# Graph attention: edge weights and the running numbers are read by VectorE from a PSUM bank

**Profiler page.** How to read it: one execution, slowest core, us unless ns; L and a number is a source line. 1 busy time by engine, 2 the same in 40 slices (tenths; PEclk the granted TensorE clock), 3 DMA queues, 4 the chain that set the end, 5 groups by cost and what they waited for, 6 DMA issues and landing times. The chain is left out here.

```text
span 3739.7 us, 50509 instructions
## 1 busy us (share of the span) xinstructions
PE 2903.4 (78%) x13204; PEld 2175.8 (58%) x13205; DVE 1773.7 (47%) x3400; ACT 916.8 (25%) x1573; POOL 2053.5 (55%) x2019
## 2 busy tenths in 40 slices
PE   6466677888788743999924899999999987749991
PEld 4244455555565543666614677888888854525551
DVE  5466676767666681111155344444444554511114
ACT  5200000000000132322243322233322224613230
POOL 0677777777776165222204777777777710642330
PEclk9678888889998955999967999999999998679996
DMA  4555555555444134222255555555555410432226
GB/s 156 164 149 151 150 158 146 147 148 147 145 134 129 57 127 172 83 79 80 76 187 152 155 154 153 152 153 153 153 151 149 138 32 2 150 126 86 81 83 223
DMA packets 313359, 489.08 MB, mean 131 GB/s; under 512 B 55129, under 2 KB 213146, under 8 KB 312986
## 3 DMA queue, kind: packets, MB, share of 16 engines
q0 software_dynamic: 95232, 263.59, 23.6%
q1 hardware_dynamic: 205736, 208.39, 18.0%
q10 hardware_dynamic: 12244, 15.62, 1.3%
HBM read 404.97 MB, written 82.42 MB: 130 GB/s over the span
## 5 line engine op out<-in xcount | busy, mean ns | idle before, releaser
L568 POOL DMA_INDIRECT room<-h_table,src_idx x784 | 858.5, 1095 | 364.6 <-issue 237.0
L2077 POOL DMA_INDIRECT em_msg<-xn_table,src_idx x784 | 774.9, 988 | 341.1 <-issue 240.4
L1041 PE MATMUL at_ps<-room,at_member 128*128 128x264 f32 x2336 | 658.6, 434 | 75.2 <-DVE room L906 46.6
L1041 PEld LDWEIGHTS at_ps<-room,at_member 128*128 128x128 f32 x2336 | 471.5, 211 | 210.4 <-DVE room L906 78.0
L2158 PE MATMUL em_psa<-em_msg,em_member 128*128 128x256 f32 x2336 | 520.3, 379 | 1.8 <-DVE acc L2108 1.8
L2158 PEld LDWEIGHTS em_psa<-em_msg,em_member 128*128 128x128 f32 x2336 | 443.8, 190 | 62.5 <-DVE acc L2108 2.2
L2151 PE MATMUL em_pse<-em_We,em_attr_t 128*128 128x256 f32 x1552 | 374.3, 397 | 57.8 <-DVE em_msg L2102 57.7
L2102 DVE TENSOR_TENSOR em_msg<-em_pse,em_msg 128x1024 f32<-128x1024 f32 x196 | 230.8, 1219 | 323.4 <-DMA em_msg<-xn_table,src_idx 323.2
L2204 ACT ACTIVATE em_msg<-em_msg 128x1024 f32<-128x1024 f32 x196 | 207.3, 1058 | 712.1 <-DVE em_msg L2102 704.9
L2151 PEld LDWEIGHTS em_pse<-em_We,em_attr_t 128*128 128x128 f32 x1552 | 300.0, 198 | 109.4 <-DVE em_msg L2102 68.2
L1720 POOL DMA_INDIRECT y_table<-room,m0e_dest x112 | 107.4, 959 | 323.1 <-DVE room L1740 317.9
(11 more groups left out here) (374 smaller groups left out, 3577.8 us busy)
## 6 DMA issues: line engine op xcount, KB each, us to landing
at_dst_row<-dst_flat SPq DMA_DIRECT2D x98, 512.0 KB, 5.6
em_attr<-in_edge_attr_dram SPq DMA_DIRECT2D x97, 512.0 KB, 4.5
room<-x_sorted SPq DMA_DIRECT2D x57, 516.0 KB, 3.4
room<-h_table,src_idx POOLq DMA_INDIRECT x784
at_resets<-reset_flat SPq DMA_DIRECT2D x784, 8.0 KB
cn_rows<-y_table SPq DMA_DIRECT2D x7, 1792.0 KB, 10.4
em_msg<-xn_table,src_idx POOLq DMA_INDIRECT x784
m1c_rows<-y_table ACTq DMA_DIRECT2D x7, 1792.0 KB, 10.6
```

Source lines behind the costliest of these rows:

```text
L568: pool.indirect_dma_start(msg[:, s, j, :], None, mem.h_table[:, :], bass.IndirectOffsetOnAxis(ap=mem.src_idx[:, c:c + 1].bitcast(u32), axi ...
L1041: ins = nc.tensor.matmul(ps_a[:, which, 0:MSG], member[which][:, j, :], msg[:, s, c, :], start=(j == 0), stop=False)
L2077: pool.indirect_dma_start(msg[:, s, j, :], None, mem.xn_table[:, :], bass.IndirectOffsetOnAxis(ap=mem.src_idx[:, c:c + 1].bitcast(u32), ax ...
```

**Starting point.**

| | us |
|---|---|
| time, median of 3 runs (3741.74 to 3747.17) | 3742.28 |
| the profiled execution | 3741.48 |
| its span in the profile | 3739.7 |
| PE busy (share of the span) | 2903.4 (78%) |
| GpSimd (POOL) busy | 2053.5 (55%) |
| VectorE (DVE) busy | 1773.7 (47%) |
| ScalarE (ACT) busy | 916.8 (25%) |
| gathers of attention, 784 instructions | 858.5 |
| weighting of the rows, 196 instructions of 128x1024 | 237.8 |

**Computes.**

```python
def _L0_gnn_ref(x, edge_index, W, att_src, att_dst, bias):   # 8 heads of 32
    h = jnp.einsum('nf,fhd->nhd', x, W)
    a_src = jnp.sum(h * att_src, axis=-1)
    a_dst = jnp.sum(h * att_dst, axis=-1)
    e = jax.nn.leaky_relu(a_src[src] + a_dst[dst], NEG_SLOPE)
    e_max = jax.ops.segment_max(e, dst, num_segments=N)
    e_exp = jnp.exp(e - e_max[dst])
    denom = jax.ops.segment_sum(e_exp, dst, num_segments=N)
    alpha = e_exp / (denom[dst] + 1e-16)
    msg = h[src] * alpha[:, :, None]
    out = jax.ops.segment_sum(msg, dst, num_segments=N)
...
x = x + _L0_gnn_ref(_layernorm(x, axis=-1), edge_index, ...)
x = x + _L0_ffn_ref(...)      # experts, 2 of 8
x = x + _L1_gnn_ref(...)      # relu(x[src] + edge_attr @ W_edge), summed by dst, two layers, batch norm
x = x + _L1_ffn_ref(...)      # experts, 2 of 6
```

**Change tried.** The bank that held the spread scale (ps_r) now holds the weights and the running numbers (ps_w); the spread scale moves to the bank of the carries (ps_c). The running numbers are copied into PSUM once, and the marks of attention read them there. ScalarE takes the Exp of a step twice, into the slot (TensorE sums it for the denominator) and into the PSUM bank, and the weighting reads it there. The first marks of a step, and the marks of further tiles, wait until the Exp is through, since ScalarE writes the bank that they read.

```diff
--- before.py
+++ after.py
@@ -724,7 +724,7 @@
         ps_s = ctx.enter_context(nc.psum_tensor("at_pss", [P, 2, 512], fp32))
         ps_t = ctx.enter_context(nc.psum_tensor("at_pst", [P, 512], fp32))
         ps_c = ctx.enter_context(nc.psum_tensor("at_psc", [P, 512], fp32))
-        ps_r = ctx.enter_context(nc.psum_tensor("at_psr", [P, 512], fp32))
+        ps_w = ctx.enter_context(nc.psum_tensor("at_psw", [P, 512], fp32))
         made, taken = sem("made"), sem("taken")
         first_marked, first_spread = sem("first_marked"), sem("first_spread")
         more_marked, more_spread = sem("more_marked"), sem("more_spread")
@@ -743,6 +743,8 @@
         turn = ps_t[:, 0:P]
         turn_back = ps_t[:, P:2 * P]
         cross = [ps_c[0:1, w * VW:w * VW + P] for w in range(2)]
+        spread_of = ps_c[:, 2 * VW:2 * VW + HEADS]
+        weight_of, places = ps_w[:, 0:P], ps_w[:, P:2 * P]
         edge_of = [ps_c[0:1, w * VW + P:(w + 1) * VW] for w in range(2)]
         block = ctx.enter_context(nc.Block(no_gpsimd_drain=True))
 
@@ -805,10 +807,11 @@
             dve.sem_inc(more_read, 1)
             nc.vector.memset(zeros[:, :], 0.0).then_inc(made, 1)
             nc.vector.memset(bound[:, :, :], -BIG).then_inc(made, 1)
-            dve.wait_ge(made, 2)
+            nc.vector.tensor_copy(places, mem.iota_row[:, :]).then_inc(made, 1)
+            dve.wait_ge(made, 3)
 
             def mark(dst, b, t):
-                return nc.vector.scalar_tensor_tensor(dst[:, :, :], mem.iota_row[:, :].unsqueeze(1).to_broadcast([P, CB, P]),
+                return nc.vector.scalar_tensor_tensor(dst[:, :, :], places.unsqueeze(1).to_broadcast([P, CB, P]),
                                                       col(mem.neg_base, t),
                                                       cols(mem.dst_e, b * CB, CB).unsqueeze(2).to_broadcast([P, CB, P]),
                                                       op0=ALU.subtract, op1=ALU.is_equal)
@@ -897,6 +900,7 @@
 
             def mark_first(k, p, first):
                 b = 2 * k + p
+                dve.wait_ge(weighted, k + 1)
                 dve.wait_ge(first_read, b + 1)
                 mark(member[p], b, first).then_inc(first_ready, 1)
 
@@ -904,7 +908,8 @@
                 dve.wait_ge(weighted, k + 1)
                 part = msg[:, s, quarter * HC:(quarter + 1) * HC, :].rearrange("p c (h w) -> p (c h) w", w=HW)
                 nc.vector.tensor_tensor(part[:, :, 0:HD], part[:, :, 0:HD],
-                                        part[:, :, HD:HW].to_broadcast([P, HC * HEADS, HD]), ALU.mult).then_inc(msg_done, 1)
+                                        weight_of[:, quarter * HC * HEADS:(quarter + 1) * HC * HEADS].unsqueeze(2)
+                                        .to_broadcast([P, HC * HEADS, HD]), ALU.mult).then_inc(msg_done, 1)
 
             def rescale(k, pairs):
                 first, _, further = pairs
@@ -912,13 +917,15 @@
                 dve.wait_ge(first_out, 2 * k + 2)
                 dve.wait_ge(more_out, further + 1)
                 of_tile = tile_at(acc, first).rearrange("p (h w) -> p h w", w=HW)
-                nc.vector.scalar_tensor_tensor(of_tile, ps_r[:, 0:HEADS].unsqueeze(2).to_broadcast([P, HEADS, HW]), 1.0, of_tile,
+                nc.vector.scalar_tensor_tensor(of_tile, spread_of.unsqueeze(2).to_broadcast([P, HEADS, HW]), 1.0, of_tile,
                                                op0=ALU.add, op1=ALU.mult).then_inc(rescaled, 1)
 
             def mark_further(k, p, pairs):
                 first, count, further = pairs
                 with dve.If(count > 1):
                     with dve.Fori(1, count) as r:
+                        if has(1, k):
+                            dve.wait_ge(weighted, k + 2)
                         dve.wait_ge(more_read, further + r)
                         mark(member[2], 2 * k + p, tile_of(first, r)).then_inc(more_ready, 1)
 
@@ -1033,7 +1040,7 @@
             def spread_scale(k):
                 pe.wait_ge(scale_ready, k + 1)
                 pe.wait_ge(first_ready, 2 * k + 1)
-                nc.tensor.matmul(ps_r[:, 0:HEADS], member[0][0:1, 0, :], scale_1[:, :], start=True, stop=True).then_inc(scale_spread, 1)
+                nc.tensor.matmul(spread_of, member[0][0:1, 0, :], scale_1[:, :], start=True, stop=True).then_inc(scale_spread, 1)
 
             def products(which, k, s, p, half):
                 for j in range(half * HC, (half + 1) * HC):
@@ -1114,7 +1121,8 @@
 
             def weights(k, s):
                 act.wait_ge(shifted, 2 * k + 2)
-                nc.scalar.activation(weight_col(s), shift[:, :, :], ACT.Exp).then_inc(weighted, 1)
+                nc.scalar.activation(weight_col(s), shift[:, :, :], ACT.Exp)
+                nc.scalar.activation(weight_of.rearrange("p (c h) -> p h c", h=HEADS), shift[:, :, :], ACT.Exp).then_inc(weighted, 1)
 
             def copy_first(k, p, t):
                 act.wait_ge(first_summed, 2 * k + p + 1)
```

**Forecast.** Gathers were taken to set attention's pace until 600 us, with the consumers' own pace becoming the limit between 600 and 1100 us; 50 + 35 - 5 = 80 us gained gave 3662 us, range 3632 to 3700 us.

**Outcome.** The edit saved 0.96% of the run time.

The changed kernel takes 3707.03 us (median of 6 runs, 3705.95 to 3708.93); the kernel before took 3743.72 us beside it. The ratio is 0.9904, 95% interval 0.9891 to 0.9916: 36.7 us faster; between the two profiled executions, whose spans are 3739.7 and 3700.7 us, it is 39.0 us. Forecast were 3662 us, within 3632 to 3700 us.

What follows compares the result with a forecast made beforehand.

Steps and rivals of the forecast that it cites:

- 0.14 us off each gather: Attention's 784 GpSimd gathers: one PSUM operand in marks and weightings saves 0.14 us each, 110 us of GpSimd.
- 50 us gained between 100 and 600 us: Attention, 100 to 600 us: consumers wait 5.6 us a step for rows, so the whole 2.3 us a step is gained.
- 35 us gained between 600 and 1100 us: Attention, 600 to 1100 us: of 50 us that gathers save, 35 us count, as the consumers' own pace becomes the limit.
- 5 us lost by the second Exp: Attention: a second Exp of 0.43 us a step ahead of waiting marks, mostly hidden behind VectorE's work, charged 5 us.
- The rival: Attention: something else lengthens gathers, or PSUM operands cost as much; Exp and waits add 21 us, 3763 us; slower given 0.03.

**Why the prediction was right in direction and wrong in size.**

**Why the kernel is 36.7 us faster.** In the kernel before, a GpSimd gather that starts while VectorE runs a mark or weighting with two large SBUF operands ends 0.82 us behind it, and so takes up to 1.99 instead of 0.95 us. Reading the running numbers and the weights from PSUM ended that: the gathers of attention fell from 858.5 to 767.8 us in sum, 1.095 to 0.979 us each, while the edge stage's gathers stayed at 0.988 and 0.989 us. In the first 32 of 49 steps gathers set the pace before, and these steps became 52.6 us shorter. In the 16 steps behind them the consumers set it, and there marks that now wait for ScalarE's Exp made the steps 10.8 us longer. What lies outside these steps became 2.8 us longer, which leaves the 39.0 us between the two profiled spans. That gathers are held by the operands' place was the prediction's mechanism, and it is shown: with the same wait and second Exp, but marks and weighting reading SBUF, the mean gather was 1.097 us and the kernel slower than before, at 3763.48 us.

TensorE's clock doesn't explain the longer last 16 steps. Its mean granted share there was 0.93 before and 0.91 with the change, but with marks alone reading PSUM, and no wait, it was 0.91 too, and these steps took 400.8 us, as before.

The Trainium skill, "SBUF — State Buffer", Who interferes with whom, states that a VectorE instruction with two SBUF inputs contends with a GpSimd instruction that reads SBUF, and one with at most one SBUF input outside the two-port modes doesn't. The trace agrees: 124 of 130 gathers under marks were lengthened before, and 3 of 121 after.

**0.14 us off each gather: 0.116 us.** The prediction took it that only marks and weightings hold gathers. VectorE's comparisons of fp32 rows into bf16, 0.75 us long, hold them too. Before, they cost 2.5 us in sum: of 66 gathers that began close to one (from 0.3 us ahead of it to its end), 42 began 0.05 to 0.08 us behind its start and went through. After the change 128 gathers began close to one, 2 of them at that distance, and the comparisons cost 18.7 us. One gather began 0.24 us behind such a comparison and took 1.33 us.

**50 us gained between 100 and 600 us: 36.9 us in 21 steps.** The forecast gain per step was 2.3 us, from 22.4 down to 20 us. The steps went from 22.0 to 20.2 us, 1.76 us each, and 16 gathers x 0.116 us is 1.86 us. The mechanism held; the term was too large by the gather's excess that stayed and by a starting pace read too high. The 5.6 us of waiting that the prediction gives to a step is that of one of 19 waits; over 21 steps it is 5.0 us, which still covers the gain.

**35 us gained between 600 and 1100 us: this step failed most.** It counted 70% of what gathers save over the whole stretch. The 50.5 us of waits for landed rows were not spread evenly: only 6.0 us of all such waits stood between 850 and 1250 us, where every step has marks and products of a further tile and takes 25 us. So gathers could give something only up to step 31, and gave 15.7 us in steps 21 to 31. Behind that, earlier gathers only wait for a slot: 49.0 us between 600 and 1100 us, where the kernel before waited 2.6 us.

**5 us lost by the second Exp: 9 to 11 us, and by another way.** The prediction named the marks' wait, but priced it by the second Exp's 0.43 us alone and called that mostly hidden. The Exp pair itself is short, since the second begins 0.24 us behind the first. What costs is that a mark of a further tile, which waited for no Exp before, now stands behind both: 0.63 us later in 12 of the last 16 steps and 0.24 us in four, 8.5 us in sum. The steps became 10.8 us longer; with only the wait and the second Exp added to the kernel before, 9.0 us. With these marks reading SBUF again, and no wait, the kernel took 3695.5 us, 11.5 us less than with the whole change (7.0 us between the profiled executions), and the last 16 steps 401.8 instead of 411.6 us, although gathers grew by 15.1 us in sum. In steps 21 to 31 the wait was free: they took 233.2 us with and without it.

**The rival** (gathers lengthened by something else, leaving only waits, 3763 us) didn't come about for the whole change. The added wait alone did give 3763.48 us, but its profiled run, at 3750.72 us, accounts for 9.0 us of it in the last 16 steps, not for 21. That the median meets the rival's figure is luck.

In all, 50 + 35 - 5 = 80 us were forecast, and 36.9 + 15.7 - 10.8 = 41.8 us came in steps 0 to 47. The range, 3632 to 3700 us, missed by 7 us. Had the wait cost the 5 us charged for it, the time would have been about 3701 us, still outside; without the further marks' wait it was 3695.5 us, inside.

**Between marks and weightings** the gain doesn't divide. Marks alone in PSUM gave 3731.76 us and 11.7 us of gather time, weightings alone 3719.26 us and 27.6 us, both 90.7 us. With marks alone moved, the excess of gathers under weightings rose from 55.0 to 92.8 us. Mark and weighting often stand back to back, 1.28 and 1.21 us against 1.25 us from one gather to the next: a gather spared by the first meets the second.

**What to carry to other kernels.**

Find out where in a stage an engine is waited for before crediting it with a saving: the same total of waits in a coarse window hides that they end halfway, and behind that point faster gathers buy nothing while a new wait costs its full length, here 9 to 11 us in 16 steps. Count all instructions that can hold a shared resource, since relieving one passes the waiting on to the next, and a partial move can bring far less than its share. When a bank gets a second writer, look at which readers now wait that did not before, and keep those of them that stand on the path elsewhere.

**What the runs showed of the hardware that was not expected.**

- A VectorE comparison of 128x1024 fp32 into bf16, with one large SBUF operand, holds up a gather as well: end to end 0.82 us, the same as behind a mark. A gather that began 0.05 to 0.08 us behind a comparison's start went through in 0.95 us, and the comparison took longer instead: 0.784 to 0.799 us in all 42 such cases of the kernel before, against 0.75 us for most others. In none of these did VectorE stand for the whole 0.95 us of the gather. The Trainium skill, "SBUF — State Buffer", Who interferes with whom, lists `tensor_scalar` among the operations that can enter a two-port mode and then contend with GpSimd; the trace agrees with the contention (1.33 us for the gather at 786.50 us), and no run here shows the mode.
- Two Exps of 128x128 one behind the other on ScalarE start 0.23 to 0.24 us apart, though each takes 0.36 to 0.44 us: the second adds less than its duration.
- VectorE is no slower or faster with one operand in PSUM: marks 1.280 against 1.281 us, weightings 1.207 against 1.214 us.
